# A gated attention and feed-forward block on one core: three row tiles moved as two half-tile DMAs on two queues

### Which function is being tuned?

```python
x = x + tanh(g_xattn[0]) * _L0_xattn_ref(_layernorm(x), ctx_2048)
x = x + tanh(g_ffn[0]) * _L0_ffn_ref(_layernorm(x), w_gate, w_up, w_down, ln_weight)

def _L0_xattn_ref(x, weight):     # per batch: both sides rounded to fp8 by block maxima
    return einsum('emk,enk->emn', quant_dequant_act_1x128(x), quant_dequant_weight_128x128(weight))

def _L0_ffn_ref(x, w_gate, w_up, w_down, ln_weight):
    h = silu(bit_linear(x, w_gate)) * bit_linear(x, w_up)   # 8-bit rows, ternary weights
    return bit_linear(rms_norm(h, ln_weight), w_down)
```

### What was edited?

Tiles 0 and 1 of `x` are each loaded as rows 0 to 63 on the sync queue and rows 64 to 127 on ScalarE's queue. The sync queue so has one issue more ahead of batch 1, and ScalarE one more ahead of its table load. At the end tile 7 is stored likewise in two halves, the second from ScalarE's queue. The waits count two arrivals for each of the split tiles.

```diff
             def load_x_tile(j):
-                sp.dma_start(x_sb[:, j, :], x_v[:, 0, j]).then_inc(d_x[0], 16)
+                sp.dma_start(x_sb[0:P // 2, j, :], x_v[0:P // 2, 0, j]).then_inc((d_x[0], d_x_second)[j], 16)
...
             load_x_tile(0)
+            load_x_tile(1)
             load_x(1)
...
-            for j in range(J):
-                wait_y(sp, T - J + j)
-                sp.dma_start(out_v[:, B - 1, j], y[:, T - J + j, :]).then_inc(s_out, 16)
-            sp.wait_ge(s_out, 16 * (B - 1 + J))
+            wait_y(sp, T - 2)
+            sp.dma_start(out_v[:, B - 1, 0], y[:, T - 2, :]).then_inc(s_out, 16)
+            wait_y(sp, T - 1)
+            sp.dma_start(out_v[0:P // 2, B - 1, 1], y[0:P // 2, T - 1, :]).then_inc(s_out, 16)
+            sp.wait_ge(s_out, 16 * (B + 2))
...
         def _(act):
-            act.dma_start(x_sb[:, 1, :], x_v[:, 0, 1]).then_inc(d_x_second, 16)
+
+            for j in range(J):
+                act.dma_start(x_sb[P // 2:P, j, :], x_v[P // 2:P, 0, j]).then_inc((d_x[0], d_x_second)[j], 16)
             act.preload_act_table(ACT.Silu)
...
             move_q3(7)
 
+            wait_y(act, T - 1)
+            act.dma_start(out_v[P // 2:P, B - 1, 1], y[P // 2:P, T - 1, :]).then_inc(s_out, 16)
+
...
                 if t % J == 0:
-                    dve.wait_ge(d_x[t // J], 16)
+                    dve.wait_ge(d_x[t // J], 32 if t == 0 else 16)
                 elif t == 1:
-                    dve.wait_ge(d_x_second, 16)
+                    dve.wait_ge(d_x_second, 32)
```

### What did one profiled run look like?

The page is one execution under the profiler, slowest core; times in us unless marked ns, Lnnn a source line. Parts: engine busy times, 40 slices in busy tenths (PEclk is TensorE's granted clock), DMA queues, the critical chain, the costliest instruction groups (busy, mean ns, idle before and its releaser), DMA issues.

```text
span 72.8 us, 1386 instructions
## 1 busy us (share of the span) xinstructions
PE 49.1 (67%) x400; PEld 33.7 (46%) x400; DVE 62.0 (85%) x155; ACT 55.3 (76%) x84; POOL 58.7 (81%) x89
## 2 busy tenths in 40 slices
PE   0000248999899555546883896939999996959940
PEld 0000028879786464422230542616564744848920
DVE  0197999889789998989999999899999998997440
ACT  3370075998899999694799999999999999973300
POOL 6816838739899998989999998999999989559900
DMA  0889999999200000000000000000000000000185
GB/s 9 285 253 292 336 365 364 347 401 414 104 0 5 9 0 0 5 0 0 0 0 0 5 0 0 0 0 9 0 0 0 0 0 5 0 0 9 62 334 180
DMA packets 5003, 6.90 MB, mean 95 GB/s; under 512 B 260, under 2 KB 3844, under 8 KB 4996
## 3 DMA queue, kind: packets, MB, share of 16 engines
q1 hardware_dynamic: 4852, 6.69, 27.0%
q10 hardware_dynamic: 144, 0.13, 0.5%
HBM read 5.77 MB, written 1.05 MB: 94 GB/s over the span
## 4 chain that ended last, share of the span: by engine, by line
POOL 29%; PE 17%; issue 15%; DVE 15%; DMA 12%; SPq 4%; ACT 4%; POOLq 0%; DVEq 0%
DMA wg_sb<-in_L_ffn_w_gate_dram 12%; POOL hw L479 5%; DVE amax L960 5%; DVE h L948 4%; PE ps_u L1227 4%; PE ps_d L1278 4%; POOL m L448 3%; ACT w_junk L608 3%; POOL c_v L398 3%; POOL x_v L389 3%; PE ps_x L1278 2%; PE ps_g L1227 2%; POOL x1c L452 2%; PE ps_spare L1256 2%; POOL w_tern L508 2%
## 5 line engine op out<-in xcount | busy, mean ns | idle before, releaser
L479 POOL TENSOR_TENSOR hw<-h,lnw 128x1024 f32<-128x1024 f32 x6 | 14.2, 2364 | 0.3 <-DVE m L966 0.2
L948 DVE SCALAR_TENSOR_TENSOR h<-ps_u,row_scale,silu 128x1024 f32<-128x1024 f32 x8 | 10.2, 1278 | 0.4 <-issue 0.4
L667 ACT ACTIVATE silu<-ps_g,row_scale 128x1024 f32<-128x1024 f32 x8 | 8.9, 1111 | 1.1 <-PE ps_g L1227 1.1
L1227 PE MATMUL ps_u<-wuT,q2T 128*128 128x512 f16 x32 | 8.2, 377 | 2.3 <-DVE h L948 2.1
L960 DVE TENSOR_REDUCE amax<-hw 128x1 f32<-128x1024 f32 x8 | 9.7, 1207 | 0.0
L1227 PE MATMUL ps_g<-wgT,q2T 128*128 128x512 f16 x32 | 8.2, 379 | 1.4 <-ACT silu L667 1.4
L675 ACT ACTIVATE h_sq<-h 128x1025 f16<-128x1025 f32 x8 | 8.5, 1066 | 0.1
L1134 PE MATMUL ps_x<-ident_f,c_pmax 128*32 128x128 f32 x4 | 1.2, 414 | 8.7 <-DVE c_pmax L836 8.7
L1278 PE MATMUL ps_d<-wdT,q3T 128*128 128x256 f16 x48 | 6.2, 272 | 1.0 <-DVE y L985 0.7
L691 ACT ACTIVATE q3T<-ps_spare 128x512 f32<-128x512 f32 x8 | 4.9, 608 | 2.4 <-PE ps_spare L1256 2.4
L774 DVE BATCH_NORM_STATS2 bn<-x_sb 128x6 f32<-128x256 f32 x8 | 3.1, 409 | 3.3 <-DMA x_sb<-in_x_dram 3.3
(11 more groups left out here) (129 smaller groups left out, 156.6 us busy)
## 6 DMA issues: line engine op xcount, KB each, us to landing
ctx_sb<-in_ctx_dram SPq DMA_DIRECT2D x2, 512.0 KB, 5.5
wg_sb<-in_L_ffn_w_gate_dram SPq DMA_DIRECT2D x1, 1024.0 KB, 8.4
wu_sb<-in_L_ffn_w_up_dram SPq DMA_DIRECT2D x1, 1024.0 KB, 10.9
wd_sb<-in_L_ffn_w_down_dram SPq DMA_DIRECT2D x1, 1024.0 KB, 11.7
x_sb<-in_x_dram SPq DMA_DIRECT2D x3, 256.0 KB, 4.6
out_dram<-y SPq DMA_DIRECT2D x3, 256.0 KB, 2.0
lnw<-in_L_ffn_ln_weight_dram SPq DMA_DIRECT2D x1, 512.0 KB, 9.8
out_dram<-y SPq DMA_DIRECT2D x2, 128.0 KB, 2.1
```

The costliest lines, as they stand in the source:

```text
L479: pool.tensor_tensor(hw[:, t % HW_BUFS, :], h[:, t % 3, 0:F], lnw[:, :], ALU.mult).then_inc(s_hw[t], 1)
L667: act.activation(silu[:, t % 2, :], ps_g[:, :], ACT.Silu, scale=row_scale[:, t, GATE:GATE + 1]).then_inc(s_silu, 1)
L948: dve.scalar_tensor_tensor(h[:, t % 3, 0:F], ps_u[:, :], row_scale[:, t, UP:UP + 1], silu[:, t % 2, :], ALU.mult, ALU.mult).then_inc(s_h, 1)
L1227: last = pe.matmul(ps[:, c * BANK:(c + 1) * BANK], q2T[:, (t // J) % 2, t % J, k, :], wT[:, k, c * BANK:(c + 1) * BANK], start=(k == 0), s ...
```

### How fast was the old version?

| What | Value |
|---|---|
| Time, median of 3 runs | 75.17 us (74.64 to 75.23) |
| Profiled execution: time, span | 74.58 us, 72.8 us |
| Busy share of the span | PE 67%, DVE 85%, ACT 76%, POOL 81% |
| Issue to landing, tile 0 / tile 1 of x (128 KB each) | 2.6 us / 2.8 us |
| Issue to landing, last two stores (128 KB each) | 1.9 to 2.2 us |
| Moved over the whole span | 6.90 MB, nearly all before 20 us and after 67 us |

### What did the forecast say?

The prediction took both ends of the kernel to be bound by transfers. About 0 to 0.1 us worse at the start and 0.15 us gained at the end summed to minus 0.1 us, giving 75.05 us, range 74.4 to 75.6 us.

### What happened to the run time?

Run time went up by 1.2%.

| | Before | After |
|---|---|---|
| Median time | 74.66 us (74.32 to 75.23, 6 runs) | 75.62 us (75.21 to 76.27, 6 runs) |
| Ratio to before, 95% interval | | 1.0124 [1.0081, 1.0168] |
| Profiled execution's span | 72.8 us | 73.6 us |

The kernel became slower by 1.2%, 0.96 us by the medians, against a forecast of 75.05 us, a gain of 0.1 us on the 75.17 us that three runs had given. With six runs the median before is 74.66 us. The two profiled executions differ by 0.8 us, and their rows show where.

A forecast was written before the change was run, and what follows sets the result against it.

The forecast's parts named there:

- up to 0.1 us lost at the start: Start of the kernel: minus 0.15 us for tile 0, plus 0.2 us, summed to about 0 to 0.1 us worse.
- every later load on the sync queue is issued 0.42 us later: Start: loads after tile 1 on the sync queue, batch 1 among them, are issued 0.42 us later.
- a wait of 0.2 us: Start: DVE wants batch 1 at 4.07 us and is then kept waiting perhaps 0.2 us.
- The forecast's strongest rival: Both ends: batch 1 arrives the full 0.42 us late, DVE never makes it up, the tail gives nothing; 75.6 us.
- bandwidth and not the issue sets their landing: Start: bandwidth, not issue, holds back the gate weights; a stream gap of 0.1 to 0.2 us may delay them.
- I take 0.15 us: End: splitting tile 7's store gains 0.15 us, from the description of 64 rows and perhaps the wait behind tile 6.
- a shorter description of 64 rows: End: the description of 64 rows goes, part of the 0.15 us gain; no byte is saved.
- Tile 0 landed 0.15 us earlier: Start: tile 0 gets both queues first and lands at most about 0.3 us earlier, taken as 0.15 us.
- Tile 1's later issue: Start: tile 1 is issued 0.4 us later, but DVE needs it only 0.4 us after tile 0; costs little.

### Why was the prediction wrong?

The forecast was 75.05 us, 0.1 us less than the 75.17 us measured till then: up to 0.1 us lost at the start, 0.15 us won at the end. The changed kernel took 75.62 us where the one before took 74.66 us (ratio 1.0124, interval 1.0081 to 1.0168).

**The main cause: a half of 64 rows is dearer to issue than the whole tile, the sync queue has one issue more ahead of batch 1, and these issues stand on the path at both ends.** A load or store of 64 rows by 1,024 bytes held its queue for 0.52 to 0.60 us in most places, and a whole tile of 128 rows for 0.33 to 0.45 us. Cutting the same halves by columns (128 rows of 512 bytes) brought the issues back to 0.33 to 0.46 us and the ratio to 1.0049 (interval 1.0010 to 1.0088), so more than half of the loss went with the cut by rows. In the traces 0.46 us of the loss lie at the start and 0.34 us at the end.

**The step that failed at the start: "every later load on the sync queue is issued 0.42 us later".** That took a second issue at a whole transfer's price and left the others at theirs. Measured, the two halves took 1.19 us, and batch 1 was issued at 1.95 us and not at 1.15 us: 0.80 us later. With two whole tiles on the sync queue it was 1.63 us, so about 0.5 us of the 0.80 us is the extra issue and 0.3 us the dearer halves. Batch 1's own issue behind the halves took 0.58 us and not 0.42 us, as much as the other 0.16 us of the delay: VectorE began batch 1's statistics at 5.03 us and not at 4.07 us, 0.96 us later, where the forecast had a wait of 0.2 us. The forecast's strongest rival (batch 1 the full 0.42 us late and nothing won at the end, 75.6 us) had the direction right, but half the size at the start and no loss at the end.

**Why 0.96 us became 0.46 us.** In four traces with a late batch 1 (the changed kernel, the loads alone split, tiles 0 and 7 in halves on the sync queue alone, tile 1 whole on the sync queue) the last y started 65.40 to 65.44 us after the statistics of tile 2. At that distance the kernel before would have had its last y at 4.07 + 65.43 = 69.50 us. It had it at 70.00 us, so it already lost 0.50 us elsewhere, and 0.96 less 0.50 is the 0.46 us seen. With batch 1 only 0.48 us late the last y stayed at 69.98 us.

Two things go together in the three traces where those 0.5 us are lost (the kernel before, only the store split, column halves). The gate weights came late beside the rest: ScalarE waited 0.53 to 0.64 us for them, and the last y came 57.36 to 57.38 us after it began their sum. And TensorE was slow. Here are its 24 matmuls that transpose the first half of the context, and VectorE's wait for the attention product, in the kernel before and, below, in the changed kernel:

```profile
15.76 2.74 PE L1148 MATMUL ps_u<-ident,c_parts 128*128 128x128 f16 x24
...
20.32 0.61 DVE L894 SCALAR_TENSOR_TENSOR x<-ps_u,gain,x_sb 128x128 f32<-128x128 f32 x2 [0.73 <-PE ps_u L1184]
```

```profile
16.43 1.50 PE L1155 MATMUL ps_u<-ident,c_parts 128*128 128x128 f16 x24
...
20.46 0.61 DVE L901 SCALAR_TENSOR_TENSOR x<-ps_u,gain,x_sb 128x128 f32<-128x128 f32 x2 [0.22 <-PE ps_u L1191]
```

The same matmuls took 2.74 us in all three of those traces and 1.50 to 2.52 us in the others. Late gate weights alone don't cost 0.5 us: with batch 1 issued ahead of tile 1's half ScalarE waited 0.70 us for them, TensorE took 1.51 us, and the last y started 63.88 us after the maxima of the first four tiles, against 63.77 us in the changed kernel and 64.30 us in the kernel before. Which of the two sets the last y in the kernel before is not shown, since no run changed one of them alone. The forecast had rightly placed the gate weights on the chain of the kernel before, but had not worked out how far behind it batch 1 ran. With the loads alone split the kernel was slower by a ratio of 1.0079 (1.0038 to 1.0120).

**The gate weights.** The forecast held that bandwidth and not the issue sets their landing. One trace agrees: with an issue 0.49 us later (tile 1 whole on the sync queue, 4.64 against 4.15 us) the sum still began at 12.60 us. But the landing moves by itself: with loads as in the kernel before the sum began at 12.98 us in another execution. So of the 0.5 us by which it was later in the changed kernel's trace (13.10 against 12.62 us) no run shows how much is due to the change.

**The step that failed at the end: "I take 0.15 us" of gain.** From the end of the last y to the end of the span it took 2.66 us and not 2.32 us: a loss of 0.34 us. With the store alone split it was 2.67 us and the ratio 1.0068 (1.0033 to 1.0102). The forecast had counted on a shorter description of 64 rows; it took longer. Both halves were issued at once, in 0.53 and 0.55 us where the whole tile took 0.33 us. The stores of half a tile, with the time from the start of the issue to the landing as the last number, in the changed kernel and, below, with column halves:

```profile
out_dram<-y SPq DMA_DIRECT2D x1, 64.0 KB, 2.0
out_dram<-y ACTq DMA_DIRECT2D x1, 64.0 KB, 2.2
```

```profile
out_dram<-y SPq DMA_DIRECT2D x1, 64.0 KB, 1.8
out_dram<-y ACTq DMA_DIRECT2D x1, 64.0 KB, 2.0
```

The whole tile took 1.9 us. So a half by columns lands hardly sooner than the whole on the sync queue, ScalarE's queue is 0.2 us slower than it with either cut, and a row half takes 0.2 us more on both. Counted from the end of the issue there is no such difference: 1.5 us on the sync queue and 1.6 to 1.7 us on ScalarE's with either cut. It is the issue that grew, not the movement of the data. The last to land decides, and that is ScalarE's half. With both halves stored from the sync queue, one behind the other, the span closed 3.07 us after the last y.

The Trainium skill, "DMA: Bandwidth & Descriptors", section "Issuing engines are not separate DMA queues", says that transfers started by several engines run on the same 16 DMA engines and interleave, so that starting them on more queues saves only the sequencer's time. The traces agree as far as they go: a half landed no sooner after its issue than the whole tile (1.5 to 1.7 us against 1.6 us), so only the issue time was left to win, and it grew from 0.33 to 0.55 us. The Trainium skill, "Perfetto Trace Analysis", section "Summary: the profiler window per engine type", says that the profiler's window of such a DMA instruction holds a wait for a lock and the making of its descriptors, and not the movement of the data. By that the 0.2 us is spent in one of the two; a wait for the other queue it is not, since issued from the sync queue with ScalarE's queue idle, halves took 0.52 to 0.60 us as well. What costs more for 64 rows no run here shows.

**What held.** Tile 0 landed 0.15 us earlier (3.16 against 3.31 us), the figure of the forecast, though in part by luck: with the loads as before it landed at 3.60 us in another execution, and with tile 0 whole and ScalarE's queue idle at 3.06 us, sooner than in halves. Tile 1's later issue (0.62 us, where the forecast had 0.4 us) cost little: its statistics started at 3.78 us after a wait of 0.20 us. Neither could pay, since VectorE then waited 0.74 us for batch 1. ScalarE's table load, pushed from 1.14 to 2.21 us by its second issue, cost nothing: its first work waited for VectorE until 4.33 us.

### What carries over to other kernels?

Before splitting a transfer of some 128 KB, compare its issue time with its transfer time: here 0.38 us of issue stood against an estimated 0.36 us of data (128 KB at the 364 GB/s that the kernel before moved at its end), and a landing took about 2 us or more either way. Halving the data could save 0.18 us by that estimate, and a second issue costs about twice as much. If a tile must be split, time both cuts: by columns, with all 128 partitions in each half, the issue stayed at a whole transfer's price. And read what stands behind the split in the same queue, and what else holds the kernel up at the point where the late data is needed: here half of the delay was hidden by a loss that the kernel before already had.

### What did the hardware show that was not expected?

- The issue behind a row half was long too: batch 1, a whole 256 KB transfer, took 0.58 us behind two halves and 0.42 us behind whole tiles or column halves. With batch 1 between two halves it took 0.56 us, and the context load behind the last half 0.64 us where it takes 0.43 us otherwise.
- ScalarE's second half-tile load took 0.85 us, against 0.46 us for its second column half. No run tells why; the sync queue was issuing beside it in both.
- TensorE's pace before 24 us. From 16 to 24 us TensorE was busy for 7.25 us in the kernel before (54 matmuls) and for 4.99 us in the changed one (56 matmuls), although the granted clock reads 1.00 for this stretch in both. The same 16 transposes of weights took 1.91 us and 1.06 us, so by the durations TensorE went nearer to its lower level (1.2 GHz) than to 2.4 GHz in the kernel before. In the three slow traces (the kernel before, the store alone split, column halves) it had waited 0.20 to 0.31 us for ScalarE's sum over the gate weights before the transposes of the context. With batch 1 ahead of tile 1's half it waited 0.38 us there and was fast all the same, so that pause does not decide it.
- TensorE's clock. The windows of the changed kernel and, below them, of the kernel before (the granted clock is the third number from the right):

```profile
24.00:26.00 2.00, 1.07 (x16) 0.90 (x16) 2.00 (x6) 2.00 (x3) 1.90 (x4) 1.00 0.03 8
26.00:28.00 2.00, 1.31 (x13) 1.34 (x14) 2.00 (x4) 2.00 (x4) 1.88 (x3) 0.59 0.00 0
28.00:30.00 2.00, 2.00 (x24) 2.00 (x22) 1.66 (x8) 1.25 (x2) 1.67 (x6) 0.55 0.01 4
```

```profile
26.00:28.00 2.00, 1.50 (x24) 1.35 (x24) 2.00 (x5) 2.00 (x4) 1.83 (x5) 1.00 0.00 0
28.00:30.00 2.00, 1.49 (x24) 1.35 (x24) 1.65 (x9) 1.38 (x3) 1.73 (x5) 1.00 0.01 4
```

In the changed kernel the clock was at 1.2 GHz and not at 2.4 GHz for about 3.4 of these 4 us (estimated from the 0.59 and 0.55), and TensorE was busy longer for its work there. It cost nothing: GpSimd's first centring for the second normalisation began 0.49 us late ahead of the dip (24.86 against 24.37 us), and the last y 0.46 us late behind it.
